# A four-layer graph network on one Trainium2 core: attention's row sums one block earlier, and layer 3's nodes in groups

**Trace summary.** One profiled execution on the slowest core, in us unless ns is written; L12 is line 12 of the kernel. 1 busy time (PEld: TensorE's weight loads), 2 busy tenths in 40 slices (PEclk: granted clock), 3 DMA queues, 4 the chain that ended last, 5 costly groups with the idle time before them and its releaser, 6 DMA issues. The chain is left out here.

```text
span 3991.6 us, 69676 instructions
## 1 busy us (share of the span) xinstructions
PE 3291.9 (82%) x19240; PEld 2300.4 (58%) x19240; DVE 2851.5 (71%) x6145; ACT 1744.7 (44%) x3207; POOL 2368.8 (59%) x1789
## 2 busy tenths in 40 slices
PE   2899989886677886799996999969999677777764
PEld 1555555555344554577774777747777345555542
DVE  8677777745565775789896889968887456666634
ACT  1777777763454554443343343434333112222223
POOL 2677777777888883155554555545556317777730
PEclk9899999988778888899998999989999789999997
DMA  9633333343798997599996999969999415555550
GB/s 383 215 73 81 73 76 77 77 66 54 170 203 181 217 220 182 152 229 230 235 202 137 233 230 230 204 156 224 232 224 193 102 48 164 158 157 158 158 72 32
DMA packets 1185741, 649.33 MB, mean 163 GB/s; under 512 B 965298, under 2 KB 1143644, under 8 KB 1181980
## 3 DMA queue, kind: packets, MB, share of 16 engines
q1 hardware_dynamic: 1020748, 516.64, 52.7%
q0 software_dynamic: 164816, 130.66, 19.6%
HBM read 371.18 MB, written 112.08 MB: 121 GB/s over the span
## 5 line engine op out<-in xcount | busy, mean ns | idle before, releaser
L1268 POOL DMA_INDIRECT sums<-l_total,l_place x450 | 735.8, 1635 | 651.8 <-issue 373.8
L1101 PE MATMUL ps<-Thi 128*128 128x400 f16 x1600 | 566.0, 354 | 256.6 <-DVE l_L L1309 217.9
L1125 PE MATMUL ps<-Hhi,l_PThi 128*128 128x256 f16 x2500 | 682.2, 273 | 0.9 <-DMA l_PTlo<-l_elo 0.8
L1125 PE MATMUL ps<-Hlo,l_PThi 128*128 128x256 f16 x2500 | 682.2, 273 | 0.0
L1125 PE MATMUL ps<-Hhi,l_PTlo 128*128 128x256 f16 x2500 | 682.1, 273 | 0.0
L535 PE MATMUL ps<-prod,oh 128*128 128x512 f32 x880 | 514.4, 669 | 69.9 <-ACT prod L480 54.4
L299 POOL DMA_INDIRECT counts<-times,cell x280 | 508.0, 1814 | 103.8 <-issue 89.5
L1101 PE MATMUL ps<-Tlo,Thi 128*128 128x400 f16 x1600 | 565.3, 353 | 0.0
L1101 PE MATMUL ps<-Thi,Tlo 128*128 128x400 f16 x1600 | 562.2, 351 | 0.0
L417 POOL DMA_INDIRECT rows<-in_x_blocks,rec x440 | 424.2, 964 | 229.1 <-issue 125.7
L1828 POOL DMA_INDIRECT h_rows<-rows,h_sd x440 | 417.5, 949 | 176.0 <-issue 126.3
(11 more groups left out here) (242 smaller groups left out, 5816.9 us busy)
## 6 DMA issues: line engine op xcount, KB each, us to landing
l_L<-counts SPq DMA_DIRECT2D x100, 1600.0 KB
counts<-zeros SPq DMA_DIRECT2D x25, 1600.0 KB
counts<-l_L SPq DMA_DIRECT2D x25, 1600.0 KB, 6.0
l_ids<-in_ids SPq DMA_DIRECT2D x75, 384.0 KB
h_attr<-in_attr SPq DMA_DIRECT2D x220, 128.0 KB
l_attr<-in_attr SPq DMA_DIRECT2D x75, 192.0 KB
sums<-l_total,l_place POOLq DMA_INDIRECT x450
rows<-in_x_blocks,rec POOLq DMA_INDIRECT x440
```

Source lines behind the costliest of these rows:

```text
L1101: last = nc.tensor.matmul(ps[:, c % 4, 0:SC], T[a][:, t, q], T[b][:, t, cols], start=(t, a, b) == (0, 0, 0), stop=(t, a) == (1, 1))
L1125: last = nc.tensor.matmul(ps[:, 6 + k, 0:D], PT[a][:, k, t, :], HS[b][:, t, :], start=(t, a, b) == (0, 0, 0), stop=(t, a) == (W - 1, 1))
L1268: pool.indirect_dma_start(out=self.io["sums"], out_offset=bass.IndirectOffsetOnAxis(ap=place[:, k, q:q + 1], axis=0), in_=total[:, k, q, : ...
```

**Old kernel.**

| what | us |
|---|---|
| median of three runs | 3988.54 |
| the profiled execution | 3993.32 |
| its span in the trace | 3991.6 |
| busy: TensorE / VectorE / GpSimd / ScalarE | 3291.9 / 2851.5 / 2368.8 / 1744.7 |
| attention layer 1, from TensorE's first logits to the next layer's start | 1644.8 to 2136.3 |
| layer 3's nodes, from the first DMA issue to the end | 3857.0 to 3991.6 |
| adding a block to x on VectorE in layer 3's nodes, mean of one | 0.425 |
| a block's statistics on VectorE, mean of one, same stage | 0.415 |

**Reference program.**

```python
def _agnn_layer(h, src, dst, beta, num_nodes):          # layer 1, four times, relu between
    h_norm = h * rsqrt(sum(h * h, -1, keepdims=True) + EPS)
    logits = beta * sum(h_norm[src] * h_norm[dst], -1)
    ex = exp(logits - segment_max(logits, dst)[dst])
    alpha = ex / (segment_sum(ex, dst)[dst] + EPS)
    return segment_sum(alpha[:, None] * h[src], dst)

sums = segment_sum(edge_attr, src)                      # first step of layer 2, 64 features
counts = segment_sum(ones, src)

h = (1.0 + eps) * x + agg                               # layer 3, after its edges
h = relu(h @ W1 + b1) @ W2 + b2
h = (h - mean(h, 0)) * rsqrt(var(h, 0) + BN_EPS) * gamma + beta
x = layernorm(x + relu(h))                              # and out
```

**Modification.** In attention's layers 1 to 3 the ids and edge features are loaded, compared, merged and copied one block earlier than before (both of the first two blocks at the layer's start), so that the sums of block w+1 are merged ahead of the mixing of block w. In the first block of all four layers TensorE mixes block 0 before the logits of block 2. In layers 1 to 3 the transposes of the late pairs (`head`) come after two chunks of the first logits in place of four, and each chunk waits only for the pairs that it reads. The node part of layer 3 is written out over seven groups: loads of its own for eps, the sum with eps made in place, transposes two groups ahead and the first matmul one group ahead of the second, batch statistics per group, rectifying by groups in place, four PSUM banks for the transposes back, and the layer norm by fives of blocks, its last step as one ScalarE activation a block instead of a VectorE operation.

```diff
@@ -1048,7 +1048,8 @@
                     if ahead:
                         load_counts(w + 3, 1 - k)
                     turn_high(w + 1, 1 - k)
-                    load_edges(w + 1, 1 - k)
+                    if w + 2 < W if isinstance(w, int) else True:
+                        load_edges(w + 2, k)
                     turn_low(w + 1, 1 - k)
                     if ahead:
                         store_logs(w + 3, 1 - k)
@@ -1056,6 +1057,7 @@
                 load_counts(0, 0)
                 load_counts(1, 1)
                 load_edges(0, 0)
+                load_edges(1, 1)
                 store_logs(0, 0)
                 store_logs(1, 1)
                 load_counts(2, 0)
@@ -1085,14 +1087,13 @@
                         f = c
                         if isinstance(w, int) and w == 0:
                             f = FIRST_CHUNKS[layer][c]
-                            if c == 4 and layer:
+                            if c == 2 and layer:
                                 for j in range(len(late)):
                                     head(j)
-                            if c >= 4 or layer == 0:
-                                need = [j for j, i in enumerate(late) if 2 * i * P < (f + 1) * SC
-                                        and (2 * i + 2) * P > f * SC]
-                                if need or layer:
-                                    pe.wait_ge(t_low, len(late) if layer else need[-1] + 1)
+                            need = [j for j, i in enumerate(late) if 2 * i * P < (f + 1) * SC
+                                    and (2 * i + 2) * P > f * SC]
+                            if need:
+                                pe.wait_ge(t_low, need[-1] + 1)
                         wait_pos(pe, logits, NSC * w + c - 3)
                         cols = slice(f * SC, (f + 1) * SC)
                         q = bass.ds(at(w) * P, P)
@@ -1127,11 +1128,16 @@
                     last.then_inc(mixed, 1)
 
                 def window_part(w, k, ahead=True, turns=()):
-                    if ahead:
+                    first = isinstance(w, int) and w == 0
+                    if ahead and not first:
                         scores(w + 2)
-                    if layer:
-                        merge(w, k)
+                    if layer and (w + 1 < W if isinstance(w, int) else True):
+                        if first:
+                            merge(0, 0)
+                        merge(w + 1, 1 - k)
                     mix(w, k, turns)
+                    if first:
+                        scores(2)
 
                 pe.wait_ge(consts, 2)
                 if layer == 0:
@@ -1205,7 +1211,9 @@
                         square(w - 1, 1 - k)
                     if ahead:
                         logs_ahead(w + 3, 1 - k)
-                    totals(w, k)
+                    if isinstance(w, int) and w == 0:
+                        totals(0, 0)
+                    totals(w + 1, 1 - k)
                     if not ahead and spans:
                         next_norms()
                     exps(w + 2, k)
@@ -1235,11 +1243,10 @@
                 square(W - 3, 0)
                 for j, i in list(enumerate(ahead_pairs))[0:4]:
                     high_pair(act, j, i, 0, next_turned, next_high)
-                totals(W - 2, 1)
+                totals(W - 1, 0)
                 square(W - 2, 1)
                 for j, i in list(enumerate(ahead_pairs))[4:8]:
                     high_pair(act, j, i, 0, next_turned, next_high)
-                totals(W - 1, 0)
                 for j, i in list(enumerate(ahead_pairs))[8:]:
                     high_pair(act, j, i, 0, next_turned, next_high)
                 square(W - 1, 0)
@@ -1386,7 +1393,7 @@
 
                 def window_part(w, k, ahead=True):
                     logit(w + 2, k, ahead)
-                    places_part(w + 1, 1 - k)
+                    places_part(w + 2, k)
                     invert(w + 1, 1 - k)
                     if not ahead and spans:
                         next_inverses()
@@ -1434,8 +1441,9 @@
                 mask(0, 0)
                 mask(1, 1)
                 logit(0, 0, before=False)
+                logit(1, 1, True)
                 places_part(0, 0)
-                logit(1, 1, True)
+                places_part(1, 1)
                 invert(0, 0)
                 if layer == 0:
                     dve.wait_ge(self.kept, 16)
@@ -1448,7 +1456,6 @@
                 next_lows(range(len(ahead_pairs))[0:4])
                 for j in range(len(ahead_pairs))[6:8]:
                     next_scale(j)
-                places_part(W - 1, 0)
                 invert(W - 1, 0)
                 finish(W - 2, 1)
                 for j in range(len(ahead_pairs))[8:]:
@@ -1918,159 +1925,223 @@
...
+            hT = sb("hT", [P, 2, 2, 512])
+            gT = sb("gT", [P, 2, 2, 512])
...
+                sp.dma_start(eps[:], io["eps"].to_broadcast([P, 1])).then_inc(first_in, 16)
                 for name, tile in (("V1", V1), ("V2", V2)):
+                    sp.dma_start(tile[:], io[name].rearrange("(t p) n -> p t n", p=P)).then_inc(weights_in, 16)
...
+                for g, (w, m) in enumerate(GROUPS):
+                    nc.vector.scalar_tensor_tensor(AGG[:, w:w + m, :], self.X[:, w:w + m, :], eps[:],
+                                                   AGG[:, w:w + m, :], ALU.mult, ALU.add).then_inc(h_ready, 1)
                 t = Tally(chain, 0)
+                for c, (lo, m) in enumerate(CH):
+                    dve.wait_ge(r2, 2 * c + 2)
+                    for h in range(2):
+                        last = nc.vector.bn_stats(bst[:, h, c, :], Z[:, h, lo:lo + m])
...
+                def residual(w):
                     dve.wait_ge(back, w + 1)
+                    nc.vector.tensor_tensor(self.X[:, w, :], ps[:, w % 4, 0:D], self.X[:, w, :],
+                                            ALU.add).then_inc(resid, 1)
+                def statistics(w):
+                    dve.wait_ge(resid, w + 1)
+                    nc.vector.bn_stats(st[:, w, :], self.X[:, w, :]).then_inc(stats, 1)
+                def variances(g):
+                    dve.wait_ge(stats, 5 * g + 5)
+                    for w in range(5 * g, 5 * g + 5):
+                        last = nc.vector.bn_aggr(mv[:, w, :], st[:, w, :])
+                    last.then_inc(var_ready, 1)
+                def shifts(g):
+                    five = slice(5 * g, 5 * g + 5)
+                    dve.wait_ge(std_ready, g + 1)
+                    nc.vector.reciprocal(std[:, five], std[:, five]).then_inc(inv_ready, 1)
+                    dve.wait_ge(inv_ready, g + 1)
+                    nc.vector.scalar_tensor_tensor(off[:, five], mv[:, five, 0], -1.0, std[:, five], ALU.mult,
+                                                   ALU.mult).then_inc(shifted, 1)
+                for w in range(W):
+                    residual(w)
+                    if w:
+                        statistics(w - 1)
+                    if w and w % 5 == 0:
+                        variances(w // 5 - 1)
+                    if w >= 7 and w % 5 == 2:
+                        shifts(w // 5 - 1)
+                statistics(W - 1)
+                variances(fives - 1)
+                shifts(fives - 1)
...
+                def turns(g):
+                    w, m = GROUPS[g]
+                    pe.wait_ge(h_ready, g + 1)
+                    wait_pos(pe, moved, 2 * g)
                     for t in range(2):
+                        for x in range(m):
+                            last = nc.tensor.transpose(ps[:, t, x * P:(x + 1) * P],
+                                                       AGG[:, w + x, t * P:(t + 1) * P], self.ident[:])
                         last.then_inc(turned, 1)
+                def first(g):
+                    n = GROUPS[g][1] * P
+                    pe.wait_ge(moved, 2 * g + 2)
+                    wait_pos(pe, r1, 2 * g)
                     for h in range(2):
                         for t in range(2):
+                            last = nc.tensor.matmul(ps[:, 2 + h, 0:n], V1[:, t, h * P:(h + 1) * P],
+                                                    hT[:, g % 2, t, 0:n], start=t == 0, stop=t == 1)
                         last.then_inc(z1, 1)
+                def second(g):
...
+                turns(0)
+                turns(1)
+                pe.wait_ge(weights_in, 96)
+                first(0)
+                for g in range(len(GROUPS)):
+                    if g + 2 <= last_group:
+                        turns(g + 2)
+                    if g + 1 <= last_group:
+                        first(g + 1)
+                    second(g)
+                for w in range(W):
+                    pe.wait_ge(rectified, 2 * (w // 4) + 2)
+                    wait_pos(pe, resid, w - 3)
                     for h in range(2):
+                        last = nc.tensor.transpose(ps[:, w % 4, h * P:(h + 1) * P], Z[:, h, w * P:(w + 1) * P],
```

(176 more changed lines are left out.)

8 lines of the change are left out of this document (removed).

**Predicted.** GpSimd's back-to-back indirect DMAs were taken to end attention's layers 1 to 3, and TensorE's groups then VectorE's blocks to set layer 3's nodes; 30 + 35 = 65 us less gave 3923 us, between 3899 and 3945.

**Effect.** Faster: a run takes 1.4% less time than it did.

The kernel after takes 3926.49 us (median of 4 runs, 3922.71 to 3934.59) against 3988.11 us before (4 runs, 3983.68 to 3989.94): ratio 0.9855, 95% interval 0.9838 to 0.9872, so 1.45% faster (the two medians divided give 0.9845, inside the interval). The profiled execution has a span of 3932.8 us.

What follows compares the result with a forecast made beforehand.

Steps and rivals of the forecast that it cites:

- the node term: Layer 3's nodes: 19 us from the first part and 16 from the second, together 35 us less.
- the attention term: Attention's layers 1 to 3: each layer 10 us shorter, 30 us in three.
- The first part: Layer 3's nodes: overlapped groups at about 8.4 us of TensorE, an earlier start and prompter batch statistics give about 19 us.
- The second part: Layer 3's nodes, up to the last write: about 0.9 us a block on VectorE and 6 us around it, 16 less.
- Attention's first indirect DMA 10 us earlier: Layers 1 to 3: first scatter starts 7.7 us earlier, following the second exponential's cast; earlier head transposes give about 2 more.
- 10 us a layer: Layers 1 to 3: the first scatter's earlier start shortens each layer by 10 us, 30 in three.
- those DMAs run back to back: Layers 1 to 3: GpSimd's indirect DMAs follow without gaps, so a layer ends at the first scatter plus 25 steps.
- The mixing side's slack: Layers 1 to 3: mixing gains little, having slack at the end; VectorE stood idle 19.9 us before layer 2's first instruction.
- GpSimd's step of 17.3 us: Layers 1 to 3: GpSimd's indirect DMAs take 18.5 us a block, about 17.3 without the three initial waits.
- The strongest way to a slower kernel: Attention: ScalarE's copies wait for landings one block closer, holding every mixing 1 us: 75 us, 3998 us; chance of slower 0.02.

**Why the prediction was right, and which of its terms were not.**

It forecast 3923 us (3899 to 3945) as the sum of 30 us from attention and 35 us from layer 3's nodes; 3926.5 us was measured. The main cause of the gain is the node part: with it alone the kernel took 3939.7 us against 3985.0 (ratio 0.9891), and the stage went from 134.6 to 93.1 us there, to 94.7 in the kernel after. The total came out within 4 us because the two terms missed on opposite sides, which is luck: the node term was too small by some 5 us, and the attention term too large by 8 or more, on a mechanism that did not hold.

- **Layer 3's nodes, 35 forecast, 40 measured.** The first part, from the stage's start to the batch coefficients, went from 83.4 us (3857.0 to 3940.4) to 62.2 us (3838.1 to 3900.3): 21 against 19 forecast. The two matmul steps, 3.71 us each where each was waited for, took 3.44 and 3.43 in an unbroken stream, so that a group took 7.74 us, not 8.4. The second part, with the stores, went from 51.2 to 32.5 us: 19 against 16. VectorE's step of a block was 0.65 us for the two long operations (0.32 for the addition, 0.33 for the statistics) and 0.81 with the small ones (4.05 us for five blocks), not 0.9: single operations last 0.41 and 0.42 us on average there too, but each starts before the one ahead of it has ended, and adding the means oversized the term.
- **Attention's first indirect DMA 10 us earlier: right.** It starts 41.8 us into layer 1 instead of 52.3. That a layer ends with these DMAs was right too: in all eight kernels it ended 5.4 to 5.8 us after GpSimd had issued the last one.
- **Hence 10 us a layer: wrong.** The layers got 7.3, 4.8 and 3.2 us shorter, and against unchanged attention in another execution 3.0, 4.5 and -2.9. The step that failed is "those DMAs run back to back", so that a layer ends at the first one plus 25 steps of their own whatever the mixing side does. They are paced by that side. TensorE was busy 320.0 of 320 us in the middle of layer 1 before the change (318.7 after), ScalarE's copy of a block's sums started 0.1 us behind TensorE's merge, and GpSimd's transfers 1.0 us behind the copy, 1.8 at most, in blocks 1 to 18 before and 2 to 18 after; only in the last six blocks did they fall further behind, by up to 10.5 us before and 4.9 after. One block in the middle of layer 1, before and then after:

```profile
1836.34 0.49 ACT L1187 COPY l_total<-ps 128x390 f32<-128x390 f32 x1 [7.84 <-PE ps L1111]
1837.87 1.56 POOL L1268 DMA_INDIRECT sums<-l_total,l_place  x1 [6.71 <-issue]
```

```profile
1814.03 0.48 ACT L1193 COPY l_total<-ps 128x390 f32<-128x390 f32 x1 [7.03 <-PE ps L1112]
1815.54 1.56 POOL L1275 DMA_INDIRECT sums<-l_total,l_place  x1 [7.05 <-issue]
```

- **The mixing side's slack was spent.** The prediction counted on it at a layer's end. It was 20 us, and the change used up 10: VectorE waited 10.3 us for the logits of block 2, which now follow the mixing of block 0, and the last mixing of layer 1 ended at 481.3 us instead of 471.3. So block 24's transfers, issued by 486.1 us before, were issued by 478.8 us: 7 us gained, not 10.5. The shift comes from the order together with the row sums one block forward: the order added alone moved the last mixing by 1.6, 5.9 and 4.5 us in the three layers. With the order alone the mixing of block 0 began 35.2 us into layer 1, in the kernel after at 41.5, behind two merges ahead of which TensorE stood 5.3 and 0.6 us for VectorE's comparison of ids.
- **An earlier first transfer is worth nothing by itself.** The new order of the first block, added alone to a kernel with the new nodes, started it 9.6 us earlier than there and made the kernel 12 us slower (3952.0 against 3939.7). The row sums one block forward, without the order and the earlier head transposes, gave 13 us (3926.9) with a first transfer no earlier (53.1 us into layer 1 against 52.5).
- **GpSimd's step of 17.3 us as a property of its own: wrong, though the number was near.** From block 1 to block 24 of layer 1 its mean was between 17.2 and 17.9 us in every kernel, but for different reasons: it follows the copies, as in the kernels before and after, or it waits for its own landings (or addresses), as where the last step of the addresses came one block later. With the old order the landings of blocks 1 and 2 took 2.8 and 3.7 us beyond the issue, in stretches where the DMA engines' share was 0.95 and 0.96; with the late addresses too they took 5.5 and 6.4 us, at 1.15 and 1.06 (packets in flight at once add up, so the share can pass 1). Over the three layers of all eight traces 303 of GpSimd's waits ended with a landing: 2.7 us on average where the share over the step was below 0.8 (18 waits), 4.7 between 0.8 and 1.05 (63), 5.8 above (222). With the old order, freeing VectorE of its wait of 9.4 us let the mixing chain run ahead and made the kernel slower (ratio 0.9880 against 0.9833), and the first steps of GpSimd longer. That the load on the DMA engines is the reason fits these figures, but no run isolated it.
- **The strongest way to a slower kernel did not come.** It was that ScalarE's copies would wait for landings one block closer and hold back every exponential by 1 us. The copies started 0.1 us behind TensorE's merge, and 72 of the 75 exponentials waited for VectorE's maxima (319 us in all, 258 before). The closer wait for landings exists, but on VectorE, where the addresses are made, and costs 9.4 to 11.3 us at a layer's start, only with the old order. In the kernel after, that wait is 6.4 us in three layers, 5.9 before.

What stays open: with the old order kept, the kernel took 3918.9 us (ratio 0.9833, 0.9815 to 0.9851), below the kernel after (0.9855, 0.9838 to 0.9872), with intervals that overlap; the earlier head transposes gave 8 us (3926.9 to 3918.9) with overlapping runs. Profiled executions also differ by up to 11 us in attention code that is the same, and by 6.4 us (740.9 and 734.5) in the stages between attention and layer 3's nodes, which nothing changed, so attention's share of the gain is known only as between about 5 and 22 us: 61.6 us by the medians less 39.9 in the node part is 21.7, and the lengths of the three layers give 15.3 or, against the other execution of the same attention code, 4.6. By times alone it is 14 to 16: the ratios 0.9855 and 0.9891 are 14 us apart, and the gains of 61.6 and, with the new nodes alone, 45.3 us differ by 16.

**What to carry to other kernels.**

Before a chain is given a step of its own, look at what each of its starts follows: here GpSimd's transfers followed a copy by 1.0 us, so another engine set their pace, and starting the first one 10 us earlier was worth nothing by itself. When an idle time at a stage's end is to be won back, look at the second chain that ends there and ask what the change does to it: 20 us of slack on the mixing side was spent half by the reordering that fed the other side. Size a run of short operations on one engine by the distance of their starts, not by the sum of their mean durations (0.65 against 0.84 us here), and count the small ones between them (0.16 us a block here). Moving a producer one block forward also moves the wait for its double buffer one block closer, and on an engine that works in order that wait stands ahead of everything behind it.

**What was not expected of the hardware.**

The wait for the landing of six small indirect DMAs went with the other traffic: 2.8 us at a DMA share of 0.95 and 178 GB/s, 5.5 and 6.4 us at 1.15 and 1.06 and 231 and 237 GB/s. The Trainium skill, "DMA: Bandwidth & Descriptors", says under "Rules for kernel authors" that an accumulating DMA has to wait for the semaphore of an earlier one on the same bytes; no run here tried it without the wait. The traces show some 6 us of 17.6 a block between a block's last issue and the next one's first, and where the next block's copy came last that wait was not what held GpSimd.
